# Slicing two tiles inside the expert layer, dense slicing weights, a shorter front: a two-layer graph network with experts and a state-space mixer on eight cores

## The chip, the cores and the metric

One Trainium2 chip, all 8 cores of it. Each core runs the same program on its own 16 of the 128 graphs and exchanges nothing with the others. The metric is the device time in microseconds of the slowest core. The matrix engine is TensorE (PE in the profile), the elementwise engines are VectorE (DVE), ScalarE (ACT) and GpSimd (POOL); SyncE (SP) only issues transfers.

## The reference

The input is x, 128 graphs of 64 nodes with 128 features, and an adjacency matrix for each graph. Four residual layers follow one another:

- first graph layer: normalise, Wh = h W, masked softmax of a pair score over the neighbours, weighted sum, elu
- expert layer: normalise; one shared and 8 routed two-matrix networks 128 -> 512 -> 128 with an exact gelu; the two largest router weights of each node mix the routed ones
- second graph layer: the same with a leaky score and a gelu
- last layer: slicing, a bidirectional state-space mixer over the 64 slices of each graph, and deslicing

The slicing, which the change is about, is for each of 8 heads

```
sw = softmax((xm @ W_slice.T + b_slice) / temp, axis=-1)
snorm = sw.sum(2)
st = einsum('bhnc,bhng->bhgc', fx, sw) / (snorm + 1e-05)
...
out = einsum('bhgc,bhng->bhnc', ot, sw)
```

where fx and xm are two projections of the 64 nodes, sw are the 64 x 64 slicing weights of a head and a graph, st are the slices that the mixer works on, ot is the mixer's result, and the same sw spreads it over the nodes again.

## The kernel before

A core's 16 graphs are 8 tiles of 128 rows (two graphs in a tile), in two groups of four tiles. Names of stages carry a number for the tile or expert, and a prime for the second group. Nothing is scheduled at run time: every engine has a list of stages for each of two blocks, FIRST_ORDER (line 86) and LAST_ORDER (line 1004), and works it off in that order; semaphores hold a stage until its inputs are there. A block ends for all engines together.

The **first block** holds the first graph layer (A stages), the expert layer, the second graph layer of group 0 (C stages) and the preparation of all later weights (K, P, W stages). An expert unit is H (12 matmuls of 512 columns into four banks, line 524), two gelus per bank on ScalarE (lines 642 and 643), L (four subtractions on VectorE that give the low half in bf16, line 743), Y (48 matmuls of 128 columns, line 539) and T (VectorE adds the result to X, line 759). There are 9 units for each group. Expert weights arrive by the sync queue in two stage buffers; VectorE casts the high half (W, line 876), GpSimd subtracts the low half (W, line 425). "Hot-n" is n matmuls on zeros (line 612). P0 folds W_x with W_slice into weff: GpSimd centres W_x (line 481), TensorE multiplies (lines 625 and 627), VectorE divides by the temperature (P1-1, line 913); Y-0 shares the bank with it. GpSimd's P0-0 first presets h3hi and h3lo (lines 477 and 478).

The **second block** starts with the second graph layer of group 1 (C0' to C12'), woven into the slicing of group 0. For a tile the slicing is, on VectorE, Fa (row maxima and subtraction, lines 1458 and 1463), Fe (sum, reciprocal, product, lines 1469 to 1476), Fb (normaliser and U, lines 1484 to 1492) and Fc (low half, line 1501); on ScalarE the copies Fa, Fc and Ft and the exp Fe; on TensorE Fa (6 matmuls of 512 columns, lines 1061 to 1063), Fb (line 1098), Fc (line 1113) and Ft (line 1126). The weights stand in swbd, where each head has a 128 x 128 block with the two graphs on its diagonal and zeros beside them (Wz writes the zeros, lines 1626 and 1627). GpSimd writes the upper half of the product (Fe, line 1425), VectorE the lower (line 1476). Ft transposes the 8 blocks of a tile into two banks, and ScalarE copies them out in two copies (line 1330).

Then comes the mixer: DT and D1 to D3 (step sizes, many small VectorE operations), X-0 to X-4 (the projection in five chunks, with a convolution of three taps, lines 1347 to 1558), Sx, Sm, Z, Sa (the scans), Sb, Sc, Sd (the output projection, bank 1), Se (deslicing, 8 matmuls a tile into bank 0, line 1285), one copy of it (line 1401) and Sg with the transfer out. Group 1 is sliced (Fa-0' to Fc-3') while group 0 goes through X.

## Time and profile before

| | |
|---|---|
| median of 3 runs | 325.55 us |
| the three runs | 325.55, 336.65, 324.06 us |
| the profiled execution | 324.1 us, span of its slowest core 322.4 us |
| spans of the eight cores | 318.8 to 322.4 us, granted clock 0.968 to 0.989 |
| TensorE busy | 285.7 us (89%) |
| VectorE, ScalarE, GpSimd busy | 244.1, 204.0, 100.6 us (76%, 63%, 31%) |

All times of the trace are microseconds from the first instruction of the slowest core. TensorE's matmuls overlap, so its busy time counts the tail of each as well. In a timeline row the bracket holds how long the engine had been idle and what ended it. The granted clock is a share of full speed; 1.00 is 2.4 GHz and 0.50 is 1.2 GHz.

### The profile page before, as it was taken

How to read it: one execution, taken by the hardware profiler on the slowest of the kernel's cores; microseconds unless marked ns; L12 is line 12 of the kernel's file. 1: busy time of each engine (PE TensorE's matmuls, PEld its weight loads, DVE VectorE, ACT ScalarE, POOL GpSimd, SP SyncE). 2: the span in 40 equal slices, each digit the busy share in tenths (PEclk: the TensorE clock that was granted, in tenths of full speed). 3: DMA queues.
4: the chain of work that ended last, by engine and by line, in shares of the span. 5: the costliest groups of instructions: out<-in, count | busy, mean ns of one | idle time of the engine just before them, and what ended most of it. 6: DMA issues, size and time to landing. Idle time of an engine off the chain costs nothing.

```text
span 322.4 us, 7410 instructions; the slowest of 8 cores (318.8 to 322.4 us)
## 1 busy us (share of the span) xinstructions
PE 285.7 (89%) x2857; PEld 188.7 (59%) x2894; DVE 244.1 (76%) x624; ACT 204.0 (63%) x366; POOL 100.6 (31%) x113
## 2 busy tenths in 40 slices
PE   7778799889989999896576599989999999999996
PEld 3444385866766658674255365485555466666564
DVE  5385887889999684897998789984979984699520
ACT  1400999999999999995357385894246564322331
POOL 5340722427604004314213123132071214533210
PEclk9976999999999999999999999999999999999999
DMA  4993162030141000000000000000000000000000
GB/s 106 207 243 87 59 212 66 11 124 2 35 127 57 2 3 2 1 2 0 2 0 3 0 2 19 0 8 2 1 2 18 0 5 14 16 11 2 8 12 16
DMA packets 8618, 12.00 MB, mean 37 GB/s; under 512 B 3771, under 2 KB 5317, under 8 KB 8582
## 3 DMA queue, kind: packets, MB, share of 16 engines
q1 hardware_dynamic: 8582, 11.51, 13.1%
q8 instruction: 23, 0.38, 0.5%
...
## 4 chain that ended last, share of the span: by engine, by line
PE 31%; DVE 12%; issue 5%; POOL 2%; ACT 1%; SPq 1%; DMA 1%; ACTq 0%; POOLq 0%; DVEq 0%
PE bank L1062 6%; PE bank L1063 6%; PE bank L1061 5%; PE bank L1242 2%; PE bank L1285 2%; PE bank L1299 2%; POOL swbd L1425 1%; PE bank L1222 1%; PE bank L1259 1%; PE bank L1191 1%; DVE cv L1555 1%; DVE U L1492 1%; DVE rowmax_d L1458 1%; SPq L1648 1%; PE bank L1126 1%
## 5 line engine op out<-in xcount | busy, mean ns | idle before, releaser
L743 DVE TENSOR_TENSOR g_lo<-bank,g_hi 128x512 bf16<-128x512 f32 x72 | 46.5, 682 | 9.4 <-ACT bank L643 9.0
L642 ACT ACTIVATE g_hi<-bank,b 128x512 bf16<-128x512 f32 x72 | 51.2, 711 | 1.7 <-PE bank L526 1.2
L539 PE MATMUL bank<-w_hi,g_hi 128*128 128x128 bf16 x288 | 49.1, 219 | 0.7 <-DVE g_lo L743 0.5
L643 ACT ACTIVATE bank<-bank,b 128x512 f32<-128x512 f32 x72 | 49.6, 689 | 0.0
L541 PE MATMUL bank<-w_hi,g_lo 128*128 128x128 bf16 x288 | 49.1, 219 | 0.0
L540 PE MATMUL bank<-w_lo,g_hi 128*128 128x128 bf16 x288 | 49.1, 219 | 0.0
L539 PEld LDWEIGHTS bank<-w_hi,g_hi 128*128 128x128 bf16 x288 | 28.2, 98 | 2.3 <-DVE g_lo L743 0.8
L525 PE MATMUL bank<-h2lo,w_hi 128*128 128x512 bf16 x71 | 26.9, 379 | 2.9 <-DVE g_lo L743 2.2
L540 PEld LDWEIGHTS bank<-w_lo,g_hi 128*128 128x128 bf16 x288 | 28.2, 98 | 1.2
L541 PEld LDWEIGHTS bank<-w_hi,g_lo 128*128 128x128 bf16 x288 | 28.2, 98 | 0.0
L425 POOL TENSOR_TENSOR w_lo<-w_stage,w_hi 128x1024 bf16<-128x1024 f32 x9 | 19.5, 2173 | 25.6 <-DVE w_hi L876 25.4
L526 PE MATMUL bank<-h2hi,w_lo 128*128 128x512 bf16 x71 | 26.9, 379 | 0.1
L1425 POOL TENSOR_TENSOR swbd<-em_d,rden_d 64x512 f32<-64x512 f32 x8 | 12.3, 1543 | 40.0 <-DVE rden_d L1472 40.0
L524 PE MATMUL bank<-h2hi,w_hi 128*128 128x512 bf16 x58 | 22.1, 381 | 1.0 <-DVE g_lo L743 0.8
L1434 POOL TENSOR_TENSOR xd<-xtok,fd 128x512 f32<-128x512 f32 x8 | 10.0, 1249 | 39.9 <-DVE attT_c L1602 39.9
L759 DVE SCALAR_TENSOR_TENSOR X<-bank,mask,X 128x128 f32<-128x128 f32 x64 | 17.9, 340 | 4.3 <-PE bank L541 3.9
L1417 POOL TENSOR_TENSOR delta<-diag,dtm 128x512 f32<-128x512 f32 x16 | 18.1, 1151 | 5.2 <-DVE dtm L1535 4.6
L492 POOL TENSOR_TENSOR inw_lo<-inw_stage,inw_hi 128x1168 bf16<-128x1168 f32 x4 | 9.6, 2409 | 24.4 <-ACT inw_hi L717 24.4
L1062 PE MATMUL bank<-UT_lo,inw_hi 128*128 128x512 bf16 x40 | 15.2, 379 | 0.6 <-issue 0.5
L1063 PE MATMUL bank<-UT_hi,inw_lo 128*128 128x512 bf16 x40 | 15.2, 379 | 0.0
L1062 PE MATMUL bank<-inw_lo,UT_hi 128*128 128x16 bf16 (+1 forms) x64 | 14.7, 274 | 0.4 <-issue 0.3
L612 PE MATMUL bank<-zeros 128*128 128x512 bf16 x38 | 13.7, 521 | 1.5 <-DVE zeros L879 1.2
...
## 6 DMA issues: line engine op xcount, KB each, us to landing
...
```

Source lines behind the costliest of these rows:

```text
L425: pool.tensor_tensor(m.w_lo[:, e, :], m.w_stage[e % 2][:], m.w_hi[:, e, :], ALU.subtract).then_inc(k_.w_lo, 1)
L524: pe.matmul(psH[k][:], m.w_hi[:, e, f], m.h2hi[:, at], start=True, stop=False)
L525: pe.matmul(psH[k][:], m.w_hi[:, e, f], m.h2lo[:, at], start=False, stop=False)
L526: pe.matmul(psH[k][:], m.w_lo[:, e, f], m.h2hi[:, at], start=False, stop=True).then_inc(c.hidden_ps, 1)
L539: pe.matmul(out, m.g_hi[e % 3][:, k, tok(t)], m.w_hi[:, e, d], start=(k == 0), stop=False)
L540: pe.matmul(out, m.g_hi[e % 3][:, k, tok(t)], m.w_lo[:, e, d], start=False, stop=False)
L541: last = pe.matmul(out, m.g_lo[e % 3][:, k, tok(t)], m.w_hi[:, e, d], start=False, stop=(k == FFC - 1))
L642: act.activation(m.g_hi[e % 3][:, k, :], psH[k][:], ACT.Gelu, bias=bias)
L643: act.activation(psH[k][:], psH[k][:], ACT.Gelu, bias=bias).then_inc(c.gelu, 1)
L743: dve.tensor_tensor(m.g_lo[e % 3][:, k, :], psH[k][:], m.g_hi[e % 3][:, k, :], ALU.subtract).then_inc(p.lo, 1)
L1062: pe.matmul(out, l_hi, r_lo, start=False, stop=False)
L1063: return pe.matmul(out, l_lo, r_hi, start=False, stop=stop)
```

## The change

Six things change together.

1. **Two tiles move.** The slicing functions leave the second block and can be called in both. Tiles 0 and 1 (EARLY = 2) run at the end of the first block, in the banks 6 and 7 of the graph layer. The buffers of the slicing are allocated from the start; the first graph layer's own buffers become views of them.
2. **Dense weights.** swbd becomes sw, 64 columns a head with no zero blocks. Wz and GpSimd's Fe go; VectorE does the whole product. Fb contracts 64 rows of one graph at a time; Ft becomes 16 products of 64 x 64 with the identity, into one bank, with one copy; Se becomes 16 matmuls of 64 x 64 into two banks (0 and 1), with two copies. Bank 1 is also Sd's, so Sd(T) now waits for the copy of Se(T-1).
3. **The front.** P0's product goes to bank 7, and the wait for weff moves from Y-0 to A18. The presets of h3hi and h3lo get a stage of their own (P0-2), ahead of A1. VectorE does A13 before P1-0 and P1-1. Hot-7, Hot-6, Hot-8 and Hot-3 are replaced by smaller ones and by Warm-0, 1, 2 (4, 5 and 4 matmuls on zeros), which wait for z, x1 and the second variance. W-1 moves behind A16 on VectorE.
4. **GpSimd waits.** W-1 waits for the second normalisation of group 0, W-2 for the first normalisation of group 1.
5. **Table.** One small exp stands at the start of ScalarE's second block.
6. **New orders** for all engines in both blocks.

```diff
 FIRST_ORDER = {
-    "tensor": """Hot-12 Hot-1 Hot-1 K1 A3 A4 A6 Hot-7 A7 A8 Hot-6 P0-0 Hot-8 Hot-3 A14 A15 Hot-2 H-0 A3' H-1 Y-0 ...
-        ... Y-5' H-7' Y-6' H-8' Y-7' C12 Y-8'""",
-    "scalar": """K0 A3 E6 A6 A7 A10 A14 A15 A16 H-0 A3' P3-0 H-1 H-2 M0 A18 H-3 H-4 P3-1 E6' A6' P6-0 A7' P5-0 P5-1 A10' H-5 H-6
-        ... C7 H-6' C8 H-7' H-8' P6-2 C12 P6-3""",
-    "gpsimd": """P1-0 P1-1 P1-2 P1-3 K0 A1 W-0 P0-0 A12 A1' P1-4 W-1 ...
-    "vector": """... A11 B11 A12 P1-0 P1-1 A13 W-2 A0' A15 A16 A1' A17 A2' L-0 ... L-8' C12 T-7' T-8'""",
+    "tensor": """Hot-2 Hot-2 Hot-2 Hot-2 Hot-2 Hot-2 Hot-1 Hot-1 K1 A3 A4 Hot-2 A6 Hot-2 Hot-3 A7 A8 Hot-5 Warm-0 P0-0 Warm-1
+        Warm-2 A14 A15 Hot-2 H-0 A3' H-1 A4' H-2 A6' Y-0 A18 A7' A19 A8' H-3 Y-1 Y-2 H-4 ... Y-4' Fa-0 H-6'
+        Y-5' Fb-0 H-7' Y-6' Fc-0 Ft-0 H-8' Fa-1 Y-7' Y-8' Fb-1 Fc-1 Ft-1""",
+    "scalar": """K0 A3 E6 A6 A7 P3-0 A10 P5-0 A14 A15 A16 H-0 A3' H-1 H-2 A6' E6' A18 A7' P6-0 P5-1 A10' H-3 M0 P3-1 H-4 A14' H-5
+        ... C8 H-4' H-5' C12 P6-1 P3-2 Fa-0 Fe-0
+        H-6' H-7' P5-3 Ft-0 Fc-0 H-8' Fe-1 Fa-1 P6-2 P6-3 Fc-1 Ft-1""",
+    "gpsimd": """P1-0 P1-1 P1-2 P1-3 K0 P0-2 A1 W-0 P0-0 A12 A1' P1-4 W-1 ...
+    "vector": """... A11 B11 A12 A0' A13 P1-0 A15 A16 W-1 A1' A17 A2' P1-1 L-0 ... Fa-0 T-3' Fe-0 T-4' L-6' Fb-0 L-7'
+        T-5' T-6' Fc-0 Fa-1 L-8' Fe-1 P2-0 T-7' Fb-1 T-8' Fc-1""",
...
+EARLY = 2
+def slicing_tensor(pe, m):
+    def Fb(g, t):
+        for h in range(HEADS):
+            for b in range(2):
+                last = pe.matmul(m.f_st[T >= EARLY][h // 4][half_rows(b), (h % 4) * HPW:(h % 4 + 1) * HPW],
+                                 m.sw[t % 2][half_rows(b), h, :], m.fx[t % 2][half_rows(b), h, :], start=True,
+                                 stop=True)
+    def Ft(g, t):
+        for h in range(HEADS):
+            for b in range(2):
+                rows = half_rows(b)
+                last = pe.matmul(m.f_st[T >= EARLY][0][rows, h * NODES:(h + 1) * NODES], m.sw[t % 2][rows, h, :], m.ident[rows, rows],
+                                 start=True, stop=True)
...
             def W(_g, e):
                 pool.wait_ge(k_.w_hi, e + 1)
+                if e == 1:
+                    pool.wait_ge(s.normed2, 1)
+                elif e == 2:
+                    pool.wait_ge(s.normed, GROUPS)
...
+            def Warm(_g, k):
+                pe.wait_ge((s.z, s.x1, s.veps2)[k], 1)
+                for _ in range((4, 5, 4)[k]):
+                    pe.matmul(psH[FFC - 1][:], m.zeros[:, 0:P], m.zeros[:], start=True, stop=True)
...
 LAST_ORDER = {
+    "tensor": """Fa-2 Fa-3 C3' C4' Fb-2 C6' Ft-2 Fc-2 Fb-3 C8' Fc-3 Ft-3 X-0 X-1 C12' DT Fa-0' Fa-1' Fa-2' Fb-0' X-2 Fb-1' Fc-0'
+        X-3 Ft-0' X-4 Ft-1' DA Fa-3' Fb-2' Fc-1' Sx-0 ... Sb-2' Se-0' Z-3' Sc-2' Sg-0' Sd-1' Sb-3' Se-1'
+        Sc-3' Sd-2' Sg-1' Se-2' Sd-3' Sg-2' Se-3' Sg-3'""",
+    "vector": """C0' C4' C1' Fa-2 C2' Fa-3 Fe-2 C5' Fb-2 Fe-3 C7' Fc-2 Fb-3 Fc-3 C9' C10' C11' X-0 C12' DT Fa-0' D1 Fa-1' X-1
+        Fe-0' Fa-2' Fe-1' Fb-0' D2 Fb-1' X-2 X-3 Fc-0' D3 Fe-2' X-4 Fb-2' ...
...
             def Sd(g, t):
-                after(pe, s.ot, T)
+                after(pe, s.fT, T)
...
             def Se(g, t):
-                for h in range(HEADS):
-                    side = slice(h % 2 * HP, h % 2 * HP + HP)
-                    last = pe.matmul(b_fT[side, h // 2 * P:(h // 2 + 1) * P], m.ot[t % 2][:, h * HP:(h + 1) * HP],
-                                     m.swT[g % 2][t][:, h, :], start=True, stop=True)
+                for pair in range(HEADS // 2):
+                    for turn in range(2):
+                        for b in range(2):
+                            h, rows = 2 * pair + (b + turn) % 2, half_rows(b)
+                            last = pe.matmul(b_fT[b][half_rows(h % 2), pair * NODES:(pair + 1) * NODES],
+                                             m.ot[t % 2][rows, h * HP:(h + 1) * HP], m.swT[g % 2][t][rows, h, :],
+                                             start=True, stop=True)
...
-                act.copy(m.fT[t % 2], b_fT[:]).then_inc(s.fT, 1)
+                for b in range(2):
+                    last = act.copy(m.fT[t % 2].rearrange("p (k b j) -> p k b j", b=2, j=NODES)[:, :, b, :],
+                                    b_fT[b][:, 0:HEADS // 2 * NODES].rearrange("p (k j) -> p k j", j=NODES))
```

## Rows read from the trace of the kernel before

**Rows 1.** Page: span, and TensorE's granted clock in 40 slices, in tenths.
```profile
span 322.4 us, 7410 instructions; the slowest of 8 cores (318.8 to 322.4 us)
...
PEclk9976999999999999999999999999999999999999
```

**Rows 2.** Busy time by stage, all engines: stretch, length, busy us, clock.
```profile
0.00:34.00 34.00, 27.03 (x133) 14.92 (x136) 19.38 (x75) 7.86 (x20) 11.87 (x26) 0.85 0.63 152
34.00:145.60 111.60, 103.36 (x1139) 75.48 (x1153) 93.54 (x244) 108.89 (x195) 37.13 (x30) 1.00 0.16 51
58.00:149.50 91.50, 85.30 (x994) 64.14 (x1003) 75.42 (x202) 88.60 (x159) 29.63 (x24) 1.00 0.10 32
151.00:211.00 60.00, 46.10 (x489) 29.02 (x494) 52.76 (x146) 35.69 (x62) 14.98 (x14) 1.00 0.02 4
211.00:322.40 111.40, 105.99 (x1053) 66.25 (x1061) 74.61 (x151) 48.47 (x85) 34.13 (x39) 1.00 0.03 8
```

**Rows 3.** TensorE alone, the front: stretch, length, busy us, granted clock.
```profile
16.00:18.00 2.00, 1.56 (x9) 1.00 1.07 318
...
20.00:22.00 2.00, 2.00 (x6) 0.50 1.07 304
```

**Rows 4.** Timeline of TensorE, the front: start, us, instruction, idle before.
```profile
19.44 1.76 PE L625 MATMUL bank<-b_slice,end_row 1*128 1x512 f32 x2 [1.88 <-issue]
...
24.73 3.17 PE L612 MATMUL bank<-zeros 128*128 128x512 bf16 x7
...
29.40 0.89 PE L596 MATMUL bank<-ident,xh_a 128*128 128x128 f32 x4
...
32.15 0.39 PE L524 MATMUL bank<-h2hi,w_hi 128*128 128x512 bf16 x1
```

**Rows 5.** Timeline of VectorE: the front, and the first work of the second block.
```profile
15.41 2.21 DVE L876 CAST w_hi<-w_stage 128x1024 bf16<-128x1024 f32 x1 [2.33 <-DMA w_stage<-in_experts]
...
25.91 1.11 DVE L157 TENSOR_SCALAR xh_a<-X,mv_a,rstd_a 128x128 f32<-128x128 f32 x4
...
150.88 0.87 DVE L141 BATCH_NORM_STATS2 stats_c<-X 128x6 f32<-128x128 f32 x4 [0.33 <-PEq L348]
```

**Rows 6.** Groups of ScalarE by line and shape: busy us, mean ns, idle before.
```profile
L1330 ACT COPY swT<-bank 128x512 f32<-128x512 f32 x16 | 8.6, 587 | 7.9 <-PE bank L1126 7.8
...
L642 ACT ACT_TABLE_LOAD x4 | 5.1, 1283 | 0.1
...
L717 ACT CAST inw_hi<-inw_stage 128x1168 bf16<-128x1168 f32 x4 | 4.6, 1172 | 0.0
...
L266 ACT COPY attT_c<-p_c 64x256 f32<-64x256 f32 x4 | 1.6, 408 | 0.0
```

**Rows 7.** Groups of TensorE.
```profile
L1242 PE MATMUL bank<-xtok,K 64*64 64x64 f32 x256 | 9.4, 221 | 0.0
...
L1126 PE MATMUL bank<-ident,swbd 128*128 128x128 f32 x64 | 8.4, 275 | 1.9 <-DVE U L1492 1.8
...
L1285 PE MATMUL bank<-swT,z_c 128*64 128x128 f32 x64 | 4.4, 278 | 0.2 <-DVE ygT_lo L1612 0.2
```

**Rows 8.** Groups of VectorE, and the GpSimd half of the weights.
```profile
L1492 DVE TENSOR_TENSOR U<-bank,rs 128x256 f32<-128x256 f32 x16 | 6.0, 419 | 0.3
...
L1476 DVE TENSOR_TENSOR swbd<-em_d,rden_d 64x512 f32<-64x512 f32 x8 | 5.5, 689 | 0.3
...
L1458 DVE TENSOR_REDUCE rowmax_d<-bank 128x8 f32<-128x512 f32 x8 | 5.5, 682 | 0.0
...
L1484 DVE TENSOR_SCALAR sn<-bank 128x4 f32<-128x4 f32 x16 | 1.8, 151 | 0.3 <-PE bank L1098 0.3
...
L1626 DVE MEMSET swbd<- 64x512 f32 x2 | 1.0, 485 | 0.2 <-issue 0.2
...
L1425 POOL TENSOR_TENSOR swbd<-em_d,rden_d 64x512 f32<-64x512 f32 x8 | 12.3, 1543 | 40.0 <-DVE rden_d L1472 40.0
```

**Rows 9.** Timeline of TensorE: after a half-array stage, and the drain.
```profile
165.56 0.38 PE L1062 MATMUL bank<-weff_lo,h3hi 128*128 128x512 bf16 x1 [0.16 <-issue]
```

More of the change, by code:

```diff
@@ new lines @@
+    "vector": """K0 A0 A1 A2 K1 A4 A5 W-0 A7 A9 A11 B11 A12 A0' A13 P1-0 A15 A16 W-1 A1' A17 A2' P1-1 L-0 C4 W-2 L-1 R-0 A4' A5'
+        R-1 W-3 L-2 W-4 P3-0 M2 A7' A9' A11' P1-4 T-0 W-5 B11' A12' L-3 A13' T-1 L-4 T-2 W-6 P3-1 L-5 A16' A15' A17' T-3
+        W-7 W-8 L-6 T-4 R-0' L-7 T-5 R-1' L-8 T-6 T-7 L-0' T-8 C0 C1 M2' C2 L-1' C5 L-2' P1-2 C7 P1-3 T-0' T-1' L-3' C9
+        C10 L-4' C11 T-2' L-5' C12 Fa-0 T-3' Fe-0 T-4' L-6' Fb-0 L-7' T-5' T-6' Fc-0 Fa-1 L-8' Fe-1 P2-0 T-7' Fb-1 T-8'
+        Fc-1""",
@@ L331, in second_layer_vector, with by_head, spread, three @@
     return dict(C0=C0, C1=C1, C2=C2, C4=C4, C5=C5, C7=C7, C9=C9, C10=C10, C11=C11, C12=C12)
+EARLY = 2
+def by_head(ap):
+    return ap.rearrange("p (h c) -> p h c", c=HP)
+def spread(ap, n=HP):
+    return ap.rearrange("p (h c) -> p h c", c=1).to_broadcast([P, HEADS, n])
+def three(pe, out, l_hi, l_lo, r_hi, r_lo, start, stop):
+    pe.matmul(out, l_hi, r_hi, start=start, stop=False)
+    pe.matmul(out, l_hi, r_lo, start=False, stop=False)
+    return pe.matmul(out, l_lo, r_hi, start=False, stop=stop)
@@ L434, in K0 @@
                 pool.memset(m.maskT[:], 1.0).then_inc(k_.preset, 1)
+                for u in range(2):
+                    last = pool.memset(m.fx[u][:, :, HP:HPW], 1.0)
+                last.then_inc(m.f.ones, 1)
             def P1(_g, step):
@@ L532, in Y @@
                 after(pe, u.added, unit - 1)
-                if unit == 0:
-                    pe.wait_ge(w.weff, 1)
                 for t in range(TPG):
@@ L624, in P0 @@
                 pe.wait_ge(k_.ones, 1)
[L625 removed]
+                pe.matmul(bC[:], m.end_row[:], m.b_slice[:], start=True, stop=False)
                 for h in range(HEADS):
[L627 removed]
+                    last = pe.matmul(bC[:, h * HP:(h + 1) * HP], m.W_x[:, h, :], m.W_sT[:], start=False,
                                      stop=(h == HEADS - 1))
                 last.then_inc(w.eff_ps, 1)
[L631 to L632 removed]
+            stages = dict(Hot=Hot, Warm=Warm, K1=K1, H=H, Y=Y, A18=A18, A19=A19, A3=A3, A4=A4, A6=A6, A7=A7, A8=A8, A14=A14, A15=A15, P0=P0)
+            in_order(FIRST_ORDER["tensor"], stages | second_layer_tensor(pe, m) | slicing_tensor(pe, m))
         @block.scalar
```

409 lines of the change are left out of this document (196 added, 213 removed).

## The prediction, made before the change was run

> **What bounds the kernel now.** I read the page first, for where TensorE's clock is low: 0.7 and 0.6 in the third and fourth of 40 slices [rows 1]. Then the busy times by stage [rows 2], then timelines at the stage borders, and last the groups, for prices. The stages have different limits.
>
> The front (0 to 34 us) is a serial chain through all engines, and its last link is TensorE. TensorE runs out of work at about 17.5 us, because P0 needs the centred W_x, and starts P0 at 19.44 after 1.88 us idle [rows 4]. Its clock is 1.00 (2.4 GHz) between 16 and 18 us, 0.50 (1.2 GHz) from 20 us [rows 3]; it is back in the fifth slice [rows 1]. So P0 and the ten zero matmuls after it (7 of them in 3.17 us [rows 4]) run at half clock and keep TensorE until A14 at 29.40, though VectorE had its input ready at 25.91 + 1.11 = 27.0 [rows 4, 5]. The first H matmul is at 32.15 [rows 4].
>
> The expert layer is held by ScalarE: busy 108.9 of 111.6 us from 34 to 145.6 [rows 2]. TensorE is close behind, 85.3 of 91.5 us from 58 to 149.5. The first work of the second block is C0' at 150.88 [rows 5].
>
> From 151 to 211 VectorE is the limit: busy 52.8 of 60 us, TensorE only 46.1 [rows 2]. From 211 to the end it is TensorE, 106.0 of 111.4. Its total cannot shrink there except by fewer or shorter matmuls.
>
> **The change, part by part**, as shifts of the end against the profiled execution, 324.1 us with a span of 322.4 (1.7 around it). The median is 325.55, 1.45 or 0.4% above.
>
> *Front.* A8 ended at about 16.3. z then had to wait for the cast W-1, 2.21 us from 15.41 [rows 5]; that cast now stands behind A16, so z starts 1.2 us earlier. P0-2 puts two presets ahead of A1 and costs the first variance some 0.4. A13 no longer stands behind weff, so xh is ready near 24.6 instead of 27.0. TensorE must be free by then. W_x is centred near 19.2; before that it has Hot-5 and Warm-0 until about 18.2, an idle gap near 1 us where there were 1.88 [rows 4]. I take it that the clock stays at 1.00: P0 takes 2.7 us instead of 5.3, nine zero matmuls 2.0, and A14 goes with its input at 24.6. A14 to the first H was 32.15 - 29.40 = 2.75 us [rows 4]. H starts at 27.35: **-4.8**. If the clock falls as before, P0 lasts until 24.6, the nine zero matmuls take 0.45 us each (3.17 / 7 [rows 4]), A14 is at 28.6 and H at 31.4: -0.8. Those are the ends; I take the first because the gap halves. What is late next is H-1: its low half waits behind A1', P1-4 and the new wait for normed2 on GpSimd's queue, W-2 to W-8 behind it. Normed2 is there at 24.6 and H-1's weights at about 32, while ScalarE ends unit 0 at 33, so it is covered by a microsecond; if not, its lateness adds in full.
>
> *Expert layer, ScalarE.* P3-0 and the cast P5-0 (1172 ns [rows 6]) move into ScalarE's waits of the front: **-1.4** with the small one. Added before the last gelu are C12 (formerly behind it), Fa-0, Ft-0, Fc-0, a copy each at 0.5 us from start to start, the exp 0.5, and two table loads at 1283 ns [rows 6], since the gelus follow: **+5.1**. Fe-1's exp, its load, Fa-1 and the last copies stand behind the last gelu.
>
> *Expert layer, TensorE.* Before Y-8' it gets Fa-0, Fa-1 (1.3 each), Fb-0, Ft-0 (1.1 each), Fc-0 (0.55): 5.3 us of work. The stage it fits into grows by 5.1 - 1.4 = 3.7. The missing 1.6 must come out of its 6.2 us of waits [rows 2]. Between 0 (all waits can be filled) and 5.3 (none can) I take the shortage itself, **+1.6**, as TensorE and ScalarE are both near full and each wait of one is partly the other's.
>
> *Border of the blocks.* C0' came 1.8 us after Y-8' ended (149.1). Now Fb-1, Fc-1 and Ft-1 stand in between: TensorE 1.1, VectorE's Fb-1 1.2, Fc-1 and Ft-1 on TensorE 1.6, ScalarE's copy 0.7, and 0.6 for latencies and border, in a row: 5.2. **+3.4**. T-8' hides beside it.
>
> *Second block up to the mixer.* VectorE loses two tiles. A tile's slicing is six large groups, of 5.5 to 6.0 us over eight tiles (first and last of them in [rows 8], 33.5 together), and three small ones of 1.6 to 1.8 (L1484 is one): 38.5 / 8 = 4.8 us. Two tiles are 9.6, the four zero fills 4 x 485 ns = 1.9 [rows 8]. The whole product on VectorE costs it nothing: 64 partitions take 689 ns for 512 columns, and the 128-partition reduction beside it 682 [rows 8]. GpSimd's half took 1543 ns [rows 8] and was waited for; that wait goes too. I leave the 7.2 us in which VectorE was not busy [rows 2] as they are, since the C' chain now has fewer tiles to hide in: C0' to C12' takes about 24 us in the new order by the same durations, of which VectorE works 20. **-11.5**. At half these waits it would be -15, at double -4.3.
>
> *Mixer.* TensorE is the limit, so each addition counts. Ft goes from 1.05 to 1.18 us busy a tile (8.4 and 9.4 us over eight, the second being the 64 x 64 form of Sb [rows 7]), 0.13 for each of six tiles; Se (8 matmuls of two passes, 4.4 us over four tiles [rows 7]) from 1.10 to the same 1.18, eight times. Together 1.3. After Fb, another half-array stage, the next stage started after 0.16 us of idle [rows 9]; for eight such places 0.5 net, as Se had half columns before. Sd now waits for the copy of Se: two copies of 256 columns at 408 ns [rows 6] and the way there make about 1 us. The order puts other work between except at Se-1' Sc-3' Sd-2' (0.4) and Se-2' Sd-3' (1.0), and the last tile's copy is 0.2 longer. In all **+3.4**. Bounds: +1 and +6. Behind Sd-3' stand Sg-2', Se-3' and Sg-3', so its wait moves the end in full.
>
> The Trainium skill, TensorEngine Tiling, Key Properties, says that a change of tiling mode drains TensorE. By it each new 64 x 64 stage would be charged twice, on entry and exit. At the 0.16 us of rows 9 that would be 16 x 2 x 0.16 = 5 us in place of 0.5, if the old forms paid nothing.
>
> ScalarE's saved copies (L1330) and the table prefetch lie beside other work and count nothing.
>
> Sum: -4.8 - 1.4 + 5.1 + 1.6 + 3.4 - 11.5 + 3.4 = -4.2, so 324.1 - 4.2 = **319.9 us**, 1.3% under that execution and 1.7% under the median. I keep it as the forecast of the median, since two of three runs lie at 324 to 325.6.
>
> **Rivals.**
> - *A: the clock still falls in the front.* TensorE still has a gap before P0, and it was enough once [rows 3, 4]. For it: the gap is not gone. Against: it halves and more zeros stand ahead. Then -0.8 instead of -4.8: 323.9.
> - *B: the transition is shorter than the VectorE count.* GpSimd's waits vanish and the new order interleaves X-0 and X-1 with the C' chain. With half of VectorE's waits gone (-3.6) and no shortage on TensorE (-1.6): 314.7.
> - *C, slower: half clock reaches into the expert units.* The front now has short zero bursts tied to waits instead of ten in a row. If the clock is 0.50 when H-0 starts, H and Y, 5.2 us of TensorE a unit, take 10.5 against ScalarE's 4.6; each such unit costs about 5 us. One unit with A's loss gives 329, two 334. It decides from two units on. Against it: the clock came back before H in the old front [rows 1], and A14, A15 and Hot-2 still precede H.
> - *D: the gain is paid back.* The tiles only change places, and the border and the expert layer cost 5.1 + 1.6 + 3.4 = 10.1 of the 11.5. With the TensorE term at its bound 5.3 and the mixer at 6, the end is 326.
>
> **How the numbers follow.** Forecast (within about 3 us) 0.50; A 0.15; B 0.18; C 0.05; D 0.12. Two per cent (6.5 us) is about what a measurement of this kernel can tell from no change, and the border for faster is 319.0. Of the forecast's 0.50 some 0.22 lies under it, all of B, and a little of A: faster 0.42. C gives 0.05 and the far end of D 0.02: slower 0.07. The rest is 0.51. The range reaches from between B and its better end (half of the waits gone and the mixer at +1: 312.5) to D's 326, and leaves out C and the outermost of B.
>
> **What would show it.** Right: a granted clock of 1.00 through 20 to 30 us and the first H near 27; C0' at 150.9 - 4.8 - 1.4 + 5.1 + 1.6 + 3.4 = 154.8; from there to the last X chunk on VectorE 48 to 50 us instead of 60; TensorE over 94% busy from then on; a wait of Sd-3' on the copy L1401. Wrong: clock 0.50 near 22 us (A); TensorE waiting on GpSimd's w_lo before H-1; TensorE idle over 10 us in the expert layer; C0' later than 157; idle of TensorE after the mixer's start of over 12 us.

## The result, and the profile after

The changed kernel takes 327.33 us (median), against 325.71 for the kernel before in the same comparison: 1.0048 times, with a 95% interval of 1.0027 to 1.0070. It is half a per cent slower, where the prediction said 319.9 and a range of 312.5 to 326.0. By the 2% that the prediction named this is no change; measured as finely as it was here, it is a small loss, where a gain had been forecast.

From the page of the changed kernel (slowest core, span 326.1 us), first the span and TensorE's granted clock in 40 slices, then span and mean granted clock of the core with the highest clock and of the slowest core:

```profile
span 326.1 us, 8059 instructions; the slowest of 8 cores (319.9 to 326.1 us)
...
PEclk9599799999999999999789999999999996899999
```

```profile
core 2: 320.7 us, clock 0.989
...
core 7: 326.1 us, clock 0.963
```

Against [rows 1] the clock is low in other and in more slices: the second (8 to 16 us), the fifth (about 33 to 41 us), the two about 163 us, and those from 269 to 285 us. Core 7 has the lowest mean clock and the longest span, core 2 the highest clock and a span 5.4 us shorter. The two go together beyond this one execution. In the 18 executions that were compared, cores (of 144) with a mean clock near 0.99 took 320.7 us on average, near 0.98 322.5, near 0.97 324.1 and near 0.96 325.5. The time that counts is that of the slowest of eight cores.

Busy time of the slowest core by stage, the same columns as [rows 2]:

```profile
0.00:31.00 31.00, 25.10 (x136) 14.18 (x137) 15.74 (x73) 9.19 (x21) 11.22 (x27) 0.89 0.67 177
31.00:151.70 120.70, 112.14 (x1237) 79.52 (x1235) 101.14 (x261) 114.56 (x202) 34.98 (x30) 0.99 0.16 44
151.70:161.20 9.50, 6.08 (x119) 5.37 (x116) 7.55 (x21) 5.30 (x10) 5.16 (x6) 0.91 0.01 3
161.20:210.90 49.70, 42.74 (x497) 25.12 (x498) 42.09 (x122) 28.09 (x50) 6.18 (x10) 0.95 0.02 5
210.90:326.10 115.20, 106.59 (x1234) 63.74 (x1232) 75.48 (x148) 47.29 (x89) 29.46 (x36) 0.97 0.03 8
```

The second block up to the mixer (161.2 to 210.9) takes 49.7 us where it took 60 [rows 2]; the work before and after it has grown. To compare the cores alike, I read five marks on all eight cores of one execution of each kernel: the first H matmul, the end of the last gelu of the experts, C0', the first Sx, the end. The table has the median over the cores, in us; the ratios are to the kernel before, from the timed runs.

| Kernel | first H | H to last gelu | to C0' | to first Sx | to the end | ratio (95%) |
|---|---|---|---|---|---|---|
| before | 29.6 | 113.6 | 5.1 | 61.8 | 109.8 | 1 |
| changed | 27.6 | 121.8 | 9.5 | 48.5 | 113.9 | 1.0048 (1.0027 to 1.0070) |
| dense form alone | 29.4 | 113.7 | 5.1 | 58.4 | 114.9 | 1.0009 (0.9978 to 1.0041) |
| dense form and front | 27.7 | 116.6 | 5.1 | 58.9 | 114.7 | 1.0045 (1.0015 to 1.0076) |
| changed, tiles put back | 28.3 | 116.8 | 7.3 | 58.5 | 114.8 | 1.0077 (1.0045 to 1.0110) |
| changed, A3' filled | 27.1 | 121.0 | 9.5 | 48.5 | 114.4 | 1.0006 (0.9980 to 1.0032) |
| changed, mixer filled | 27.5 | 121.6 | 10.1 | 48.9 | 112.1 | 0.9998 (0.9973 to 1.0023) |
| changed, no tables | 28.2 | 120.5 | 9.7 | 48.5 | 114.8 | 0.9990 (0.9965 to 1.0016) |
| changed, copy first | 27.7 | 121.7 | 10.2 | 49.5 | 110.7 | 0.9962 (0.9939 to 0.9985) |
| **A3' filled, copy first** | 27.3 | 120.9 | 10.1 | 48.5 | 110.5 | **0.9924 (0.9898 to 0.9950)** |
| the same, GpSimd waits | 27.3 | 120.5 | 10.1 | 48.5 | 110.5 | 0.9937 (0.9906 to 0.9968) |
| the same, one Y between | 27.6 | 123.1 | 10.5 | 48.5 | 110.5 | 1.0047 (1.0021 to 1.0073) |
| one Y between, weights earlier | 27.3 | 124.9 | 10.1 | 48.6 | 110.4 | 1.0036 (1.0015 to 1.0057) |
| weights earlier, GpSimd waits | 27.3 | 124.6 | 10.1 | 48.5 | 110.5 | 1.0016 (0.9985 to 1.0047) |
| both mends, one bank for Se | 27.7 | 121.0 | 10.1 | 48.5 | 112.7 | 0.9999 (0.9962 to 1.0036) |
| before, A3' filled | 29.7 | 113.9 | 5.1 | 62.0 | 109.8 | 1.0039 (1.0005 to 1.0072) |

Changed against before: -2.0, +8.2, +4.4, -13.3, +4.1.

**The clock in the front.** TensorE of core 0 of the changed kernel (stretch, length, busy us, granted clock, DMA share, GB/s), where the prediction had a clock of 1.00:

```profile
22.00:24.00 2.00, 2.00 (x7) 0.58 0.95 316
24.00:26.00 2.00, 1.78 (x7) 0.56 0.34 113
```

The clock is 0.50 for some 3 us on cores 0, 3, 4 and 6, for some 7 us on core 1, and stays at 1.00 in this stretch on cores 2, 5 and 7. In the kernel before every core has such a stretch between 19 and 32 us, of some 3 to 10 us.

**The wait ahead of A3'.** TensorE on the same core (start, us, instruction, idle time before it), and the stretches behind it:

```profile
33.25 1.12 PE L751 MATMUL bank<-ident,em_d 128*128 128x128 f32 x4 [2.84 <-DVE em_d L159]
...
37.05 0.63 PE L712 MATMUL bank<-h2hi,w_hi 128*128 128x512 bf16 x1
37.47 0.63 PE L713 MATMUL bank<-h2lo,w_hi 128*128 128x512 bf16 x1
```

```profile
34.00:36.00 2.00, 1.83 (x6) 0.50 0.85 251
36.00:38.00 2.00, 2.00 (x6) 0.50 0.22 27
```

TensorE stands idle for 2.84 us until VectorE has normalised the second group, and behind that the clock is 0.50 (1.2 GHz): the matmuls of H-1 follow each other in 0.42 us, at full clock in 0.21. It is not the front that makes them slow: it lies before, and on this core the clock was back at 1.00 from 26 to 32 us. Seven of the eight cores have such a stretch between 32 and 42 us; core 2, with the same wait of 2.84 us, has none.

**The two waits in the mixer.** TensorE of core 2, two stretches of it (length, busy, granted clock, DMA), then ScalarE of core 0:

```profile
257.26 0.38 PE L349 MATMUL bank<-wo_lo,ygT_hi 128*128 128x512 bf16 x1 [1.73 <-ACT wh_c L1497]
...
266.88 1.03 PE L1339 MATMUL bank<-R,sel 6*128 6x512 bf16 x2 [1.69 <-DMA R<-dAT]
```

```profile
266.00:268.00 2.00, 1.03 (x2) 0.69 0.26 70
268.00:270.00 2.00, 1.76 (x5) 0.50 0.00 0
```

```profile
257.41 1.28 ACT L1435 ACT_TABLE_LOAD   x1
258.70 0.26 ACT L1435 ACTIVATE dA<-dA 128x64 f32<-128x64 f32 x1
258.87 0.63 ACT L1497 COPY wh_c<-bank 128x256 f32<-128x256 f32 x2
```

Sd-2 waits 1.73 us for the copy of Se-1 (1.52 on core 0). ScalarE's queue shows why: ahead of this copy stands De', whose exponential loads a table for 1.28 us. Nine us later Sa-0' waits 1.69 us for the R6 transfer, and behind it the clock is 0.50 for some six us on core 2 (on cores 3, 4, 5 and 7 it is low too; on core 0 it is not, and its last stage takes 111.9 us against 115.3 on core 2).

### The profile page after: what moved, and what is told of

Its sections match the earlier page's. It is cut to its first block and busy times, and to the rows that moved or that the text cites. A ratio compares the mean times of both kernels' runs of the same rounds, so it can differ in the third digit from the quotient of the medians.

```text
span 326.1 us, 8059 instructions; the slowest of 8 cores (319.9 to 326.1 us)
## 1 busy us (share of the span) xinstructions
PE 292.7 (90%) x3215; PEld 187.9 (58%) x3215; DVE 242.0 (74%) x620; ACT 204.4 (63%) x369; POOL 87.0 (27%) x105
## 5 line engine op out<-in xcount | busy, mean ns | idle before, releaser
L712 PE MATMUL bank<-h2hi,w_hi 128*128 128x512 bf16 x72 | 28.2, 391 | 2.7 <-DVE g_lo L935 2.7
L725 PEld LDWEIGHTS bank<-w_hi,g_hi 128*128 128x128 bf16 x288 | 28.2, 98 | 2.7 <-DVE g_lo L935 0.7
L726 PEld LDWEIGHTS bank<-w_lo,g_hi 128*128 128x128 bf16 x288 | 28.2, 98 | 1.1
L727 PEld LDWEIGHTS bank<-w_hi,g_lo 128*128 128x128 bf16 x288 | 28.2, 98 | 0.0
L714 PE MATMUL bank<-h2hi,w_lo 128*128 128x512 bf16 x72 | 28.0, 389 | 0.0
L713 PE MATMUL bank<-h2lo,w_hi 128*128 128x512 bf16 x72 | 27.9, 387 | 0.0
L1526 POOL TENSOR_TENSOR xd<-xtok,fd 128x512 f32<-128x512 f32 x8 | 9.6, 1197 | 29.4 <-DVE attT_c L1645 16.1
L1534 POOL TENSOR_SCALAR var<-ss 128x1 f32<-128x1 f32 x8 | 1.8, 226 | 52.1 <-ACT junk L1477 51.7
L348 PE MATMUL bank<-UT_hi,inw_hi 128*128 128x512 bf16 x40 | 15.2, 380 | 0.3 <-DVE UT_lo L508 0.3
L348 PE MATMUL bank<-wo_hi,ygT_hi 128*128 128x512 bf16 x32 | 13.1, 410 | 2.4 <-ACT wh_c L1497 1.5
L348 PE MATMUL bank<-inw_hi,UT_hi 128*128 128x16 bf16 (+1 forms) x64 | 14.8, 275 | 0.0
```

The costliest lines, as they stand in the source:

```text
L348: pe.matmul(out, l_hi, r_hi, start=start, stop=False)
L712: pe.matmul(psH[k][:], m.w_hi[:, e, f], m.h2hi[:, at], start=True, stop=False)
L713: pe.matmul(psH[k][:], m.w_hi[:, e, f], m.h2lo[:, at], start=False, stop=False)
L714: pe.matmul(psH[k][:], m.w_lo[:, e, f], m.h2hi[:, at], start=False, stop=True).then_inc(c.hidden_ps, 1)
L725: pe.matmul(out, m.g_hi[e % 3][:, k, tok(t)], m.w_hi[:, e, d], start=(k == 0), stop=False)
L726: pe.matmul(out, m.g_hi[e % 3][:, k, tok(t)], m.w_lo[:, e, d], start=False, stop=False)
```

## The experiments

**One part alone: the dense form.** The kernel before, with the zero halves and GpSimd's product gone, the 64 x 64 forms of Ft and Se and the wait of Sd for the copy:

```diff
-  last = pe.transpose(b_st[h // 4][...], m.swbd[t % 2][:, h, :, :]..., m.ident[:])
+  last = pe.matmul(b_st[0][rows, h * NODES:(h + 1) * NODES], m.sw[t % 2][rows, h, :], m.ident[rows, rows], ...)
-  after(pe, s.ot, T)
+  after(pe, s.fT, T)
```

> One part alone: the kernel before with the dense slicing softmax and nothing else of the change (the zero halves and the GpSimd half of the product go, the transposed weights come in one bank and one copy, Se writes two banks, Sd waits for the copy of fT; in the mixer Se-1 and Se-2 stand ahead of Sd-2 and Sd-3). By my theory the dense form shortens the stage from C0' to the first Sx (62.0 us before, median core) by about 3 us and lengthens the stage from there to the end (109.8 us before) by 2 to 3 us, so the time stays within 1.5 us of 325.7. The rival, that the dense form is what costs the mixer its 5 us on the slow cores of the changed kernel, wants 114 to 115 us for the last stage and a time above 327. A second rival, that the last stage is longer by its new order alone, wants 110 us there and about 323.

Measured: 1.0009 (0.9978 to 1.0041), no difference that could be told. The second block up to the mixer gains 3.4 us as expected, and the last stage takes 114.9, on nearly all cores: twice what theory gave it, and what the rival wanted there, but the time did not rise with it. On core 0 TensorE's idle time in this stage is 9.0 us against 1.9 in the kernel before; four waits of Sd for the copy of Se (0.79, 1.09, 1.09 and 1.06 us) are 4.0 of it. My own swaps, which the cut above leaves out, have a part in it too, as this row of TensorE shows: the moved Se-2 waits for ygT_lo. How much of the 5.1 us is the form and how much the order was not separated.

```profile
267.56 0.65 PE L1398 MATMUL bank<-swT,z_c 64*64 64x64 f32 x29 [1.49 <-DVE ygT_lo L1648]
```

The dense form shows no gain by itself in this order.

**The dense form with the front.** The front's code and orders up to H-0, the old order behind it, all slicing in the second block.

```diff
   H-0 A3' H-1
-  A4' H-2 A6' Y-0 A18 A7' A19 A8' H-3 ...
+  Y-0 H-2 Y-1 A18 H-3 A4' A19 H-4 A6' ...
```

> The dense form and the freed front chain together, all eight slicing tiles in the second block, and behind the first H unit the old order of stages. Theory: the first H unit comes at 27.6 us as in the changed kernel (29.6 before), 2 us are gained there; and if what the change lost in the expert layer (122.3 us from the first H to the last gelu, 113.6 before) is the work of the two early tiles and their order, this stage goes back to 114 to 115 us and the time is 2 us below the run with the dense form alone, near 323. Rival: the wait of about 3 us ahead of A3', which stands right behind H-0 here too, halves the granted clock at 36 to 41 us and ScalarE waits for the next units. Then the stage takes 117 to 118 us, and the time is that of the dense form alone or up to 2 us more.

The outcome is the rival's: the first H comes 1.7 us sooner than with the dense form alone, the expert layer takes 2.9 us more (116.6, just under the rival's 117 to 118) with no early tile in it, and the ratio is 1.0045 against 1.0009, with intervals that overlap. Its mechanism is not. Cores 2 and 6 have no half clock between 28 and 50 us and take 116.5 us too; the two cores with the longest stretch of it take 117.3. ScalarE of core 2:

```profile
42.39 0.69 ACT L832 ACTIVATE g_hi<-bank,b 128x512 bf16<-128x512 f32 x1 [2.27 <-PE bank L712]
```

It waits 0.68 us for the second H unit, 2.27 for the third and 1.31 for VectorE's U at 65.72. With the dense form alone the third was 0.25 and the others under 0.25; all of ScalarE's waits in this stage are 6.3 us here and 2.3 there. What lies behind the longest of them stands on VectorE and GpSimd of the same core, and then VectorE's same instruction with the dense form alone:

```profile
37.15 1.93 DVE L1048 TENSOR_TENSOR hit<-rw,top 128x32 f32<-128x32 f32 x1
...
36.90 2.13 POOL L607 TENSOR_TENSOR w_lo<-w_stage,w_hi 128x1024 bf16<-128x1024 f32 x1 [3.75 <-DVE w_hi L1066]
```

```profile
37.06 0.19 DVE L1043 TENSOR_TENSOR hit<-rw,top 128x32 f32<-128x32 f32 x1
```

The front's new order casts the third unit's weights (W-2) on VectorE later. GpSimd's w_lo for them, which had run from 34 to 36 us, now falls on the routing, whose short comparison takes 1.93 us in place of 0.19. It does so on all eight cores. The low half g_lo of the second unit, which stands behind it, starts at 40.72 us in place of 38.90, and the third H waits 1.54 us for it. So the front's gain is paid back, and some 1 us more, by the end of the layer; the waits begin within 15 us of the first H. They come from where the casts and GpSimd's work now fall, and not from the earlier start as such. No run has the earlier start without these moves.

**The two tiles put back.** The changed kernel's front and expert order, with all eight tiles in the second block.

```diff
-EARLY = 2
+EARLY = 0
-  H-5' C12 Y-4' Fa-0 H-6' Y-5' Fb-0 H-7' Y-6' Fc-0 Ft-0 H-8' Fa-1 Y-7' Y-8' Fb-1 Fc-1 Ft-1
+  H-5' C12 Y-4' H-6' Y-5' H-7' Y-6' H-8' Y-7' Y-8'
```

> The changed kernel with the two early slicing tiles put back into the second block: front, dense form and the new order of the expert layer stay; the second block has the old order. Against the changed kernel (327.3) it tells the worth of the move of the two tiles with the new order of the second block, against the kernel with the old order behind H-0 that of the new order of the expert layer. By my theory the order alone costs little (0 to 1 us) and the move loses 5 us in the expert layer, 4 at the border of the blocks, and gains some 10 in the second block: this kernel then takes 326 to 328. Rival: the new order of the expert layer is what lengthened it, and then the first H to the last gelu takes 118 us or more here though the slicing tiles are gone, and the time is 328 to 331.

Its ratio is 1.0077 against 1.0048 for the changed kernel, so moving the tiles is worth perhaps 0.3%; the intervals overlap. The second block has its old order here, so what follows is the worth of the tiles together with that order. By stages the move costs 5.0 in the expert layer and 2.2 at the border and saves 10.0 in the second block. The first H to the last gelu is 116.8, in between the two cases I had written. The old order behind H-0 gives nearly the same (116.6), but by other waits: here no routing instruction is held up, and ScalarE waits 0.68, 0.42, 0.76, 0.57 and 0.47 us for H units on core 2. The same five waits stand in the changed kernel. So these belong to the new order, tiles or no tiles. The border takes 7.3 us, 2.2 more than before.

**Zeros ahead of A3'.**

```diff
-  H-0 A3' H-1
+  H-0 Fill-13 A3' Fill-3 H-1
+  def Fill(_g, n):
+      for _ in range(n):
+          pe.matmul(psY[1][:], m.zeros[:, 0:P], m.zeros[:], start=True, stop=True)
```

> The changed kernel with 13 matmuls of zeros between H-0 and A3' and 3 ahead of H-1, into a bank that is free there, so that TensorE is busy in the 3 us in which it waits for the attention scores of the second group. Theory (clock): the granted clock of 0.5 to 0.65 at 36 to 41 us is answered by that idle time; filled, it stays at 1.00, H-1 and H-2 run at 213 ns a matmul instead of 427, ScalarE's waits for them (1.02, 0.55, 0.48, 0.76 us on core 0) mostly go, and the stage from the first H to the last gelu falls from 122.3 to 119 or 120 us; the time falls by 2 to 3 us, to 324.5 to 325.5. Rival: the stretch follows other things (the front before it) and the clock still halves, or ScalarE is late for other reasons: then the time stays within 0.7 us of 327.3.

The clock theory holds in direction, but with less than it forecast: 1.0006, 0.42% (1.4 us) less than the changed kernel's ratio, where 2 to 3 us were expected. The two intervals overlap slightly; the zeros show the same size once more with the next mend in both kernels (0.9962 without them, 0.9924 with them). TensorE on core 0:

```profile
32.07 0.66 PE L751 MATMUL bank<-ident,em_d 128*128 128x128 f32 x4
...
33.36 0.38 PE L712 MATMUL bank<-h2hi,w_hi 128*128 128x512 bf16 x1
33.58 0.38 PE L713 MATMUL bank<-h2lo,w_hi 128*128 128x512 bf16 x1
```

```profile
34.00:36.00 2.00, 2.00 (x10) 1.00 0.65 191
36.00:38.00 2.00, 1.16 (x21) 1.00 0.00 0
```

The clock stays at 1.00 and H-1 runs at 0.21 us a matmul. The stage fell by 0.8 us only, not by 2 to 3, and to 120.9 to 121.1 on all eight cores, where it had been 120.9 to 123.2: the gain is that no core has a bad stretch, which the slowest of eight shows and a median core does not.

**The same for the kernel before.**

```diff
-  H-0 A3' H-1
+  H-0 Fill-11 A3' Fill-2 H-1
```

> The kernel before, with 11 matmuls of zeros between H-0 and A3' and 2 ahead of H-1, where its TensorE waits 2.2 us too. It asks whether the gain of the filled version is one of the change at all. In four of its eight cores the granted clock falls to 0.5 or 0.6 at 34 to 38 us. Theory: the wait is shorter here and the clock mostly stays, so the zeros give 0 to 0.5 us, ratio 0.998 to 1.000, and the filled new version stays 2 us ahead of it. Rival: the zeros give the kernel before as much as they gave the changed one (1.4 to 2.2 us), ratio 0.993 to 0.996, and the change with its two mends is worth 1 us or less.

1.0039 (1.0005 to 1.0072), if anything slower: the zeros give the kernel before nothing. In its profiled execution only core 1 had a half clock between 34 and 38 us, so there was less to mend than the four cores that I had counted.

**Zeros ahead of the two waits in the mixer.**

```diff
+  if T == 2:      # in Sd
+      for _ in range(7):
+          pe.matmul(bk[7][:], m.ident_bf[:], m.inw_hi[:, 0, 0:GW], start=True, stop=True)
+  if T == TPG:    # in Sa, ahead of its wait for R6
+      for _ in range(8):
+          pe.matmul(b_dA[0][:], m.ident_bf[:], m.inw_hi[:, 0, 0:GW], start=True, stop=True)
```

> The changed kernel with 7 idle-time matmuls ahead of Sd-2 (which waits 1.5 to 1.7 us for ScalarE's copy of fT) and 8 ahead of Sa-0' (which waits 1.6 to 1.8 us for the R6 transfer). Nothing is computed sooner by them. Theory: five of the eight cores of the changed kernel lose 2.5 to 3.4 us from the first Sx to the end because the clock halves behind these two waits (0.50 at 266 to 273 us); with TensorE busy there it stays at 1.00, all eight cores take 111.7 to 112.2 us for the last stage, and the time falls by 1.5 to 2.5 us from 327.3. Rival: the drop comes from something else in that stretch; then the last stage stays between 111.7 and 115.3 us by core and the time within 0.7 us of 327.3.

All eight cores take 112.1 to 112.2 us for the last stage (111.6 to 115.3 before), and the ratio falls by 0.5%. Nothing was computed sooner, so those 1.8 us on the median core, 3 on the worst, were the clock behind the two waits. Core 1, the same stretch:

```profile
268.00:272.00 4.00, 3.96 (x34) 1.00 0.17 43
```

**The copy ahead of the table load.**

```diff
-  X-4' De' Se-1 Xs-3'
+  X-4' Se-1 De' Xs-3'
```

> The changed kernel with one swap in ScalarE's order: the copy of Se-1 ahead of De', whose exponential loads a table (1.28 us) while Sd-2 waits for the copy. Theory: the wait of 1.5 us ahead of Sd-2 falls to 0.2, DA' behind it starts no later, Sa-0' waits 1.0 to 1.8 us as before, and the cores without a clock drop take 110.4 instead of 111.9 us for the last stage, the others likely the same, since a shorter idle time stands ahead of the drop: the time falls by 1.5 to 3 us. Rival: De' is on the path of the R6 transfer, which comes 0.6 to 0.8 us later, the wait moves to Sa-0' (2.3 us and more), the clock halves there as now, and the time stays within 0.8 us of 327.3.

Right, and more than expected: 0.9962, 0.86% below the changed kernel. The last stage is 110.4 to 111.0 us on six cores. ScalarE and TensorE of core 0:

```profile
258.69 0.64 ACT L1497 COPY wh_c<-bank 128x256 f32<-128x256 f32 x2
259.34 1.28 ACT L1435 ACT_TABLE_LOAD   x1
```

```profile
263.74 0.66 PE L1376 MATMUL bank<-ident,yg 128*128 128x128 f32 x4 [0.93 <-DVE yg L1650]
...
269.20 0.60 PE L1339 MATMUL bank<-R,sel 6*128 6x512 bf16 x2
```

The copy comes ahead of the table load, no wait is listed ahead of Sd-2, and none ahead of Sa-0' either (269.20), where I had expected 1.0 to 1.8. A new one of 0.93 stands ahead of Sc-3, which now waits for VectorE's yg. DA', which makes the R6 transfer, stood behind Sd-2 on TensorE, so one table load had lengthened both waits and brought the clock behind them. On two of the eight cores (1 and 4) the clock still falls for some 3 us near 270 us, and they take 112.1 and 112.2.

**Both mends together.**

> The swap of the run before together with the zero matmuls around A3' (which by themselves brought the changed kernel from 327.3 to 325.1). If the two gains are independent, as the theory has it, the time is the sum: 322 to 323.5 us, 1 to 2.5 below the kernel before. If what one takes away comes back at the other (the rival), 324.5 or more.

0.9924: 322.2 us against 324.6 for the kernel before, 0.8% faster, with the interval clear of 1. The two gains add up (0.42 + 0.86 = 1.28; measured 1.24). From its page:

```profile
PEclk9599999999999999999999999999999999999999
```

Over the compared executions the mean clock of the median core is 0.990, where the changed kernel has 0.971 and the kernel before 0.979. This version is faster than both kernels.

**No table loads in the expert layer.**

```diff
+  if T < EARLY:
+      act.copy(m.em[t % 2][:], m.em[t % 2][:]).then_inc(s.ex, 1)
```

> The changed kernel whose two early tiles take a copy in place of the exponential (that part of the softmax is left out), so that ScalarE loads no table of functions in the expert layer: two loads of 1.28 us go from the stage between the first H and the last gelu, one from the border of the blocks. If ScalarE bounds the expert layer (theory: its queue is full there, and every microsecond put into it lengthens the layer) the stage falls by 2.6 us, from 121.8 to 119.2 on the median core, and the time by 2 to 3.5 us. If TensorE bounds it, which waits in front of Fa-0 and the H units (the rival), it falls by less than 1 us and the time by less than 1.

Between the two: the stage falls by 1.3 us where 2.6 went from ScalarE's queue. Its timeline on core 3 shows where the rest went, to new waits for TensorE (L717 is H):

```profile
129.75 0.59 ACT L442 COPY fx<-bank 128x512 f32<-128x512 f32 x1 [1.09 <-PE bank L350]
...
136.91 0.69 ACT L837 ACTIVATE g_hi<-bank,b 128x512 bf16<-128x512 f32 x1 [1.14 <-PE bank L717]
```

The first of them, ahead of the copy of Fa-0, was there before; the second is new, and so is one of 0.31 us ahead of the last copy. So neither engine bounds the end of the expert layer alone: half of what one is relieved of comes back as a wait for the other. The ratio fell by 0.6%, more than this stage; the rest was not traced.

**GpSimd held back.** On the version with both mends:

```diff
-  if e == 1:
-      pool.wait_ge(s.normed2, 1)
-  elif e == 2:
+  if e == 1:
       pool.wait_ge(s.normed, GROUPS)
```

> The kernel with the zero matmuls and the copy first (0.9924 of before), and with GpSimd's w_lo of unit 1 held back until VectorE has normalised the second group (A2'), which took 3.00 us beside it and 1.11 us where GpSimd was idle. Theory: the two engines disturb each other; A2' takes 1.1 us, A3' starts 1.9 us sooner, H-1 then waits for w_lo itself, which begins at the end of A2' and takes its 2.2 us or less: H-1 starts 0.5 to 1 us sooner, and the stage from the first H to the last gelu (120.95) falls by 0.5 to 1 us; ratio to before 0.989 to 0.992. Rival: H-1 must wait for w_lo and the third unit's weights come later in turn, since they wait for this buffer; the stage stays or grows by up to 1 us, ratio 0.993 to 0.996. A second rival: A2' takes 3.0 us in any case, GpSimd has nothing to do with it.

The normalising of the second group on core 0, VectorE, in the changed kernel and then here, with GpSimd's w_lo of the first:

```profile
30.20 2.99 DVE L159 TENSOR_SCALAR em_d<-X,mv_a,rstd_a 128x128 f32<-128x128 f32 x4 [0.67 <-POOL rstd_a L597]
```

```profile
30.99 2.12 POOL L609 TENSOR_TENSOR w_lo<-w_stage,w_hi 128x1024 bf16<-128x1024 f32 x1
```

```profile
29.50 1.13 DVE L159 TENSOR_SCALAR em_d<-X,mv_a,rstd_a 128x128 f32<-128x128 f32 x4 [0.67 <-POOL rstd_a L597]
```

2.99 us beside GpSimd, 1.13 alone: the second rival is out. The stage gained 0.5 us, at the low end of what was expected; in the ratio nothing shows (0.9937 against 0.9924, above the expected 0.989 to 0.992, intervals overlap).

**One Y between H-6 and H-7.** On the version with both mends.

```diff
-  H-6 Y-4 Y-5 H-7 Y-6 H-8
+  H-6 Y-4 H-7 Y-5 Y-6 H-8
```

> The kernel with the zero matmuls and the copy first, and in TensorE's order of the expert layer H-6 Y-4 H-7 Y-5 Y-6 H-8 in place of H-6 Y-4 Y-5 H-7 Y-6 H-8. ScalarE waits 0.76, 0.57 and 0.47 us there for the H units, with the early tiles and without them. Theory: it waits because two Y units stand ahead of H-7, so these 1.8 us belong to the new order and the layer is as long as ScalarE's queue with its waits: the wait of 0.6 ahead of H-7 goes and the stage of 120.95 us falls by 0.5 to 1.2 us. Rival: TensorE has as much to do as ScalarE in that stretch, so the wait only moves to H-8 or to the attention stages, and the stage stays within 0.3 us.

My theory fell. The stage grew by 2.1 us. TensorE of core 0:

```profile
76.97 0.38 PE L713 MATMUL bank<-h2lo,w_hi 128*128 128x512 bf16 x1 [2.15 <-POOL w_lo L609]
```

```profile
74.18 4.58 POOL L609 TENSOR_TENSOR w_lo<-w_stage,w_hi 128x1024 bf16<-128x1024 f32 x2 [5.03 <-DVE w_hi L1072]
```

H-7 now waits 2.15 us for GpSimd's low part of its weights, which had waited 5.03 us for VectorE's cast. The second Y had covered part of that.

**The cast of these weights earlier**, without and with GpSimd's wait.

```diff
-  L-5 A16' A15' A17' T-3 W-7 W-8
+  L-5 W-7 A16' A15' A17' T-3 W-8
```

> The order H-6 Y-4 H-7 Y-5 on TensorE once more, now with VectorE's cast of the weights of unit 7 (W-7) ahead of its three stages A16', A15' and A17' and T-3 in place of behind them. In the run before this one H-7 waited 2.15 us for GpSimd's w_lo of unit 7, which had itself waited 5.0 us for that cast. Theory: ScalarE's waits of 0.76 and 0.57 us come from the place of that cast and not from too much work on TensorE; with the cast some 2.5 us sooner H-7 waits for nothing, the waits ahead of its unit go, and the stage from the first H to the last gelu falls from 120.95 to 119.5 to 120.5 us, ratio to before 0.987 to 0.991. Rival (TensorE has too much to do in this stretch): the 2.15 us go but ScalarE's waits stay 1.8 us in sum, only at other units: 120.9 us, ratio 0.991 to 0.994.

> The same with GpSimd's w_lo of unit 1 held back until A2' is through (alone it took 0.47 us from the stage). If the two are independent: 119.0 to 120.0 us for the stage and 0.986 to 0.990 of before. If the first units only come sooner to a queue of ScalarE that is full anyway, the stage is that of the run before this one.

Both missed, and neither the theory nor the rival foresaw how: 124.9 and 124.6 us. VectorE and GpSimd of core 0:

```profile
71.12 2.13 DVE L1038 TENSOR_TENSOR rw<-logits,top 128x32 f32<-128x32 f32 x1
```

```profile
71.07 2.13 POOL L609 TENSOR_TENSOR w_lo<-w_stage,w_hi 128x1024 bf16<-128x1024 f32 x1 [1.95 <-DVE w_hi L1072]
```

GpSimd now works on w_lo exactly when VectorE does the short chain of the routing, whose subtraction takes 2.13 us instead of 0.19 (at 70.56 in the run before). It ends with GpSimd's instruction. Everything behind it on VectorE is late, and H-7 waits 2.95 us for g_lo instead of 2.15 for w_lo. ScalarE of core 0 waits 3.54 us for the H unit at 87.69. So these two runs say nothing of the waits of 0.76, 0.57 and 0.47 us: the long wait took their place, and whether another order would remove them stays open.

**The price of the second bank.** On the version with both mends.

```diff
-  b_fT = bk[0:2];  rows = half_rows(b);     after(pe, s.fT, T)
+  b_fT = (bk[0][:, 0:256], bk[0][:, 256:512]);  rows = half_rows(0);  after(pe, s.ot, T)
```

> The kernel with the zero matmuls and the copy first, where Se takes the first 64 rows for both halves and writes one bank (its sums are those of one half of the nodes, twice), so that Sd has only to wait for its own bank as in the kernel before. It prices what the second bank costs the mixer: Sd-3' waits 0.86 to 1.07 us for the copy of fT, Sd-1 and Sd-2 little since the swap. Theory: the last stage falls by 0.9 us, from 110.5 to 109.6, what it took in the kernel before (109.8); the rest of what the mixer lost was the table load ahead of the copy and the clock behind it. Rival: Se itself is slower in the dense form, and then the last stage stays above 110.2. Since matmuls of one half of the rows cannot run beside those of the other here, Se may take up to 0.5 us more for each of its eight times, which the trace shows and which is taken off.

The wait of Sd-3' is gone, but the last stage takes 112.7. The eight Se, on core 0, here and in the version with both mends:

```profile
L1408 PE MATMUL bank<-swT,z_c 64*64 64x64 f32 x128 | 4.6, 220 | 0.0
...
L1408 PE MATMUL bank<-swT,hT_c 64*64 64x64 f32 x128 | 4.6, 221 | 0.0
```

```profile
L1408 PE MATMUL bank<-swT,z_c 64*64 64x64 f32 x128 | 2.9, 223 | 0.0
L1408 PE MATMUL bank<-swT,hT_c 64*64 64x64 f32 x128 | 2.8, 223 | 0.0
```

4.6 + 4.6 against 2.9 + 2.8, 3.5 us more where all of them use one half of the rows and one bank; which of the two does it, this run does not separate. With that taken off, 109.2 is left of 112.7 (an estimate): the wait is worth 1.3 us, and two banks with both halves of the rows are worth more than they cost.

## Why the prediction was wrong, step by step

The sum was -4.2; by the stages of the median core the change is -2.0 + 8.2 + 4.4 - 13.3 + 4.1 = +1.4, in the timed runs +1.6.

- *Front, -4.8; measured -2.0.* Two things were wrong, and the time of the first H, 27.35 forecast and 27.6 measured, came near by luck. The step "I take it that the clock stays at 1.00" failed on five of eight cores: the clock is 0.50 for some 3 us on four of them, whose first H stands at 27.6, and for some 7 us on core 1 (30.5). It held on cores 2, 5 and 7; core 2 has its first H at 26.5, and cores 5 and 7, with half clock from 8 to 16 us instead, at 29.0 and 29.2. What the smaller gap and the zeros did was to shorten the stretch. The base was wrong too. [rows 4] are of the slowest core, where the first H stood at 32.15; the eight cores of that execution lie between 28.5 and 32.2, median 29.6. I subtracted from one core's bad luck, and that alone is 2.5 of the missing 2.8 us.
- *ScalarE, -1.4 + 5.1 = +3.7, and TensorE's shortage, +1.6; measured +8.2 together.* This is the step that failed most. On core 2 the stage grew by 7.3 us, and all waits of ScalarE in it from 2.3 to 5.4; on core 0, with half clock behind A3', by 8.7 and from 2.3 to 6.5. So 3.1 and 4.2 us are waits, where I had 1.6, and the remaining 4.2 and 4.5 are added work, where I had 3.7. On core 2:

```profile
34.20 0.69 ACT L834 ACTIVATE g_hi<-bank,b 128x512 bf16<-128x512 f32 x1 [0.68 <-PE bank L714]
...
77.05 0.69 ACT L834 ACTIVATE g_hi<-bank,b 128x512 bf16<-128x512 f32 x1 [0.76 <-PE bank L714]
...
82.32 0.69 ACT L834 ACTIVATE g_hi<-bank,b 128x512 bf16<-128x512 f32 x1 [0.57 <-PE bank L714]
...
88.03 0.69 ACT L834 ACTIVATE g_hi<-bank,b 128x512 bf16<-128x512 f32 x1 [0.47 <-PE bank L714]
```

  I had priced a shortage of TensorE's work time and left the order out. The runs showed two other things: ScalarE waiting at fixed places of the new order, with and without the tiles (the stage takes 116.8 without them, 3.2 more than in the kernel before), and a half-clock stretch behind the wait at A3' on seven of eight cores. H-1, which I called covered by a microsecond, was not: ScalarE waits 0.7 us for it, behind A3', which I had not looked at. What I feared for H-1, a wait on GpSimd's w_lo, came at H-2 (0.92 us on core 2, and again in the filled version).
- *Border, +3.4; measured +4.4*. Of it 2.2 are there with the tiles put back too. C0' came at 158.9 us on the median core, past the 157 that I had named as a sign of being wrong.
- *Second block, -11.5; measured -13.3.* Within the bounds I gave, and 48.5 us was in the forecast's 48 to 50. The dense form is 3.4 of it, the tiles with the new order of the block 10.0.
- *Mixer, +3.4; measured +4.1 on the median core, 1.8 on the best and 5.5 on the worst.* The sum came near by errors that cancel. Se got shorter by 3.1 us (from 8.8, twice the row in [rows 7], to 5.7), where I had it longer by 0.6. The waits were larger than 1.4: 1.5 to 1.7 at Sd-2, 1.6 to 1.8 at Sa-0', 0.9 to 1.1 at Sd-3', and the clock behind them, 2 to 3 us, which I did not have at all. Sd-2 I had called covered by the order, since I looked at TensorE's order between Se and Sd and not at what ScalarE does ahead of the copy.
- *The rivals.* A's mechanism came on five of eight cores, with its sign, a clock of 0.50 near 22 us, at less than its price: 1.1 us between core 2 and the four with the short stretch, where A had 4.0. B did not come. C had half clock in an expert unit, at another place and for about a third of its price or less (1.4 us by the zeros): behind an idle time of 3 us inside the layer, not carried over from the front. The measured gain paid back is rival D in its outcome (its 326 is the nearest number), though by other terms.
- *The rule on tiling modes.* The prediction weighed the statement that a change of tiling mode drains TensorE (the Trainium skill, TensorEngine Tiling (Array Packing), Key Properties) at 5 us against 0.5. With both mends, TensorE's whole idle time in the last stage is 4.2 us on core 0 (1.9 in the kernel before), of which these three waits are 2.7 and that for Sc-3 another 0.9:

```profile
303.35 0.66 PE L1380 MATMUL bank<-ident,yg 128*128 128x128 f32 x4 [1.06 <-DVE yg L1654]
...
309.32 0.38 PE L348 MATMUL bank<-wo_hi,ygT_hi 128*128 128x512 bf16 x1 [0.86 <-ACT xh_c L1501]
...
314.71 0.23 PE L1421 MATMUL bank<-bias,ones 3*128 3x128 bf16 x1 [0.77 <-ACT wh_c L1501]
```

  The first of them, at Sc-3', was there neither in the kernel before nor in the prediction, and of the last 0.69 us were there before. What no named wait explains is 0.6 us. There is no room for 5 us of idle time; a drain hidden inside an instruction's own time would not show here.

So the two waits that can be mended were shown (0.42% and 0.86%), and together they are more than the loss. That the front gained nothing in the time was shown for the old order, with the wait behind it. What would remove the small waits at 77 to 88 us, and how the 5 us that the dense form adds to the mixer divide between form and order, stays open.
